# Unread bf16 products on TensorE between the score tiles of the second dense attention

**Profiler page.** How to read it: one execution, slowest core, us unless ns; L and a number is a source line. 1 busy time by engine, 2 the same in 40 slices (tenths; PEclk the granted TensorE clock), 3 DMA queues, 4 the chain that set the end, 5 groups by cost and what they waited for, 6 DMA issues and landing times. The chain is left out here.

```text
span 3953.4 us, 53230 instructions
## 1 busy us (share of the span) xinstructions
PE 3285.9 (83%) x19900; PEld 1438.2 (36%) x19900; DVE 2653.6 (67%) x4256; ACT 2497.0 (63%) x4197; POOL 1411.1 (36%) x1418
## 2 busy tenths in 40 slices
PE   7999999999977777777777898889887999677776
PEld 4665222222211111111111566456654466323333
DVE  5236899999666656666566677467766423478887
ACT  2212777778889989899897676367643423325554
POOL 0530782010110120010000898189820443408886
PEclk9999999999978888888888999999998999888887
DMA  4121231110111000110000111011102021480001
GB/s 138 39 71 48 56 52 34 22 30 18 31 37 17 17 17 17 20 28 1 17 1 13 29 37 37 20 29 37 37 26 67 28 70 42 63 101 0 1 18 26
DMA packets 139703, 137.32 MB, mean 35 GB/s; under 512 B 41864, under 2 KB 104372, under 8 KB 139444
## 3 DMA queue, kind: packets, MB, share of 16 engines
q1 hardware_dynamic: 130420, 115.94, 13.5%
q0 software_dynamic: 8192, 16.79, 1.8%
q10 hardware_dynamic: 832, 1.18, 0.2%
HBM read 64.90 MB, written 33.82 MB: 25 GB/s over the span
## 5 line engine op out<-in xcount | busy, mean ns | idle before, releaser
L512 PE MATMUL PS<-t 50*128 50x512 bf16 (+2 forms) x3072 | 784.0, 429 | 288.1 <-ACT t L680 241.8
L680 ACT ACTIVATE t<-PS 128x1536 f32<-128x1536 f32 (+1 forms) x704 | 931.5, 1442 | 80.7 <-PE PS L512 74.5
L831 DVE TENSOR_TENSOR t<-t 128x1536 f32<-128x1536 f32 (+1 forms) x352 | 580.0, 1718 | 113.2 <-ACT t L680 113.1
L738 DVE TENSOR_REDUCE t<-PS 128x1 f32<-128x1024 f32 x512 | 603.0, 1219 | 46.2 <-PE PS L504 39.6
L660 ACT ACTIVATE t<-PS 128x512 f32<-128x512 f32 x1024 | 529.7, 607 | 128.8 <-PE PS L512 128.1
L597 PE MATMUL PS<-t 128*9 128x512 f32 x4096 | 574.9, 635 | 3.7 <-DVE t L831 1.5
L512 PEld LDWEIGHTS PS<-t 50*128 50x128 bf16 (+2 forms) x3072 | 156.2, 97 | 1063.2 <-ACT t L680 692.2
L1992 POOL TENSOR_TENSOR t<-t 128x512 f32<-128x512 f32 x128 | 159.9, 1270 | 561.9 <-ACT t L1854 560.5
L504 PE MATMUL PS<-t 48*128 48x512 bf16 x1024 | 339.7, 388 | 8.0 <-DVE t L738 5.4
L1312 POOL DMA_INDIRECT scr<-t x128 | 126.5, 988 | 300.4 <-DVE t L1303 137.1
L1881 ACT ACTIVATE t<-PS,t 128x128 f32<-128x128 f32 x512 | 179.9, 379 | 23.9 <-DVE t L1953 23.9
(11 more groups left out here) (382 smaller groups left out, 6155.4 us busy)
## 6 DMA issues: line engine op xcount, KB each, us to landing
t<-scr SPq DMA_DIRECT2D x384, 64.0 KB
t<-t SPq DMA_DIRECT2D x128, 128.0 KB, 2.3
scr<-t SPq DMA_DIRECT2D x96, 128.0 KB, 1.8
t<-t SPq DMA_DIRECT2D x16, 512.0 KB, 11.6
scr<-t SPq DMA_DIRECT2D x2, 2560.0 KB
t<-scr SPq DMA_DIRECT2D x16, 320.0 KB, 4.0
scr<-t SPq DMA_DIRECT2D x16, 320.0 KB, 2.7
t<-t SPq DMA_DIRECT2D x68, 32.0 KB, 2.0
```

Of the source, the lines that this page charges most:

```text
L512: return e.op.matmul(PS[:, bk, :], Kx[p // 4 % 2][lo:lo + rows, j, kb * 128:kb * 128 + 128], Qx[p // 4 % 2][lo:lo + rows, j, hf * 512:hf * ...
L680: e.op.activation(dst, PS[:, bk:bk + nu, :], ACT.Sigmoid if gated(p, ps) else ACT.Exp, scale=S8).then_inc(*(AC if ps else PW).up((what, *i)))
L738: e.op.tensor_reduce(MX[p % 2][:, side, qc:qc + 1], PS[:, b0:b0 + 2, :].rearrange("p a n -> p (a n)"), AX, ALU.max).then_inc(*DV.up(("max" ...
L831: e.op.tensor_tensor(o, o, SGM[(11 * p + t) % 3][:, 0:nu, :], ALU.mult).then_inc(*DG.up((p, t)))
```

**Old kernel.**

| what | before |
|---|---|
| time, median of 3 runs | 3959.18 us (3956.35 to 3963.55) |
| profiled execution, time | 3955.51 us |
| its span | 3953.4 us |
| PE busy | 3285.9 us (83%), 19900 products |
| ACT busy | 2497.0 us (63%) |
| DVE busy | 2653.6 us (67%) |
| mean granted clock of TensorE | 0.904 |
| granted clock, 40 slices of the span | 9999999999978888888888999999998999888887 |
| ACT busy, 40 slices | 2212777778889989899897676367643423325554 |
| L680 ACT, the tiles' activations | x704, 931.5 us busy, 80.7 us idle before |
| L831 DVE, the gating multiply | x352, 580.0 us busy, 113.2 us idle before |

**Computes.**

```python
x = (sequence - mean) / jnp.sqrt(var + EPS) * ln_gamma + ln_beta
q = _split_heads(x @ Wq.T + bq)
k = _split_heads(x @ Wk.T + bk)
v = _split_heads(x @ Wv.T + bv)
scale = HEAD_DIM ** 0.5
scores = jnp.einsum('bhqd,bhkd->bhqk', q, k) / scale
scores = jax.nn.sigmoid(scores - mu) * jnp.exp(scores)
scores = scores / jnp.sum(scores, axis=-1, keepdims=True)
out = jnp.einsum('bhqk,bhkd->bhqd', scores, v)
...
return out @ Wo.T + bo
```

**Change tried.** A function `unread` is added. It issues one product of the identity's f32 memory read as bf16: 128 rows, 128 columns of weights and 512 columns that are the 256 bf16 columns taken twice, written to the first bank of the tile. The score product of the tile, with start=True, overwrites that bank right after it, so nobody reads the result. In each pass one such product stands ahead of tiles 9, 11, 13, 14 and 15, four ahead of tile 12, none ahead of tile 10, and in pass 0 one stands ahead of each of tiles 0 to 8 too. That is 9 in each of 32 passes and 9 more in the first, 297 in all.

```diff
+
+                    def unread(bk):
+                        ones = ident[:].bitcast(BF16)
+                        e.op.matmul(PS[:, bk, :].rearrange("p (a n) -> p a n", a=2), ones[:, 0:128],
+                                    ones.unsqueeze(1).broadcast_to([128, 2, 256]), start=True, stop=True)
...
                             rows_in(e, p)
                             if gated(p, ps):
                                 e.wait_ge(ONES, ("ones", p // 4 % 2))
+                            at = 11 * ps + t
+                            for _ in range(4 if at == 12 else 1 if at in (9, 11, 13, 14, 15) or at < 9 and p == 0
+                                           else 0):
+                                unread(bk)
                             for x in range(nu):
                                 y = u0 + x
                                 last = score(bk + x, p, y // 4, y % 2, y // 2 % 2, KG if gated(p, ps) else KS)
```

**Forecast.** ScalarE was taken to set the pace of the second dense attention, with VectorE's multiply close behind. Gains of 7 to 8 us less 5 us given back made -2 to -3 us: 3956 us, range 3944 to 3963.

**After the run.** New time over old: 1.0025, so close to no change.

| what | before | after |
|---|---|---|
| time, median | 3959.51 us (3956.35 to 3964.06, 10 runs) | 3970.16 us (3962.51 to 3975.64, 10 runs) |
| ratio | | 1.0025, 95% interval 1.0014 to 1.0035 |
| profiled execution, its span | 3955.51 us, 3953.4 us | 3963.79 us, 3961.7 us |
| PE busy, products | 3285.9 us, 19900 | 3333.0 us, 20197 |
| mean granted clock of TensorE | 0.904 | 0.923 |

The kernel is slower by 10.6 us by the medians (ratio 1.0025), although TensorE's clock is higher. The activation of the tiles is L689 after (L680 before), the gating multiply L840 (L831), and the unread product is L518.

What follows compares the result with a forecast made beforehand.

Steps and rivals of the forecast that it cites:

- VectorE hides ScalarE's wait: Plain passes of the second dense attention: VectorE's multiply holds the eleventh tile to 14.84 us, so the 1.22 us wait is free.
- the clock would stay at 1.00 in most passes: Second dense attention: nine more products, four in the idle gap, hold TensorE's clock; the 1.22 us waits go.
- about 0.2 us ahead of the tenth tile: Cost in the second dense attention: an unread product ahead of that tile, about 0.2 us in nine passes.
- The gain in the passes with projections: Second dense attention: 0.6 to 1.1 us in about six value projection passes, about 1 us in three output ones: 7 to 8 us.
- 1 us for each pass with an output projection: Second dense attention: a gain of about 1 us for each of three such passes, whose wait is longer.
- The late handshake: Cost in the second dense attention: ScalarE's handshake with VectorE comes late, about 0.15 us in each of 20 passes.

**Why the prediction was wrong.**

The change made the kernel slower by 10.6 us (ratio 1.0025, 1.0014 to 1.0035), where 3956 us, 3 us less than before, had been forecast, with a range that ended at 3963 us. The main cause: the higher clock gains nothing where most unread products stand, since VectorE's gating multiply sets the length of those passes. The 19 passes that had been 31.7 to 31.9 us long took 603.67 us together after, against 603.02 before, so nothing pays for what the change costs elsewhere. In the profiled executions the attention took 7.1 us more: 3.0 us in pass 0 (2.25 of them in its first half, where TensorE at its lower clock became the pace), 4.0 us in the passes with an output projection (8, 16 and 24) and those ahead of two of them (7 and 15), 0.9 us in passes 1, 9 and 17 and 0.65 us in the 19, less 1.5 us gained in the three with a value projection. Another 4.5 us lie behind the attention. The time in the first half pass is shown to be the unread products' own; for the rest it is shown where it lies, and its cause is in part argued. Without the products of passes 0, 8, 16 and 24 the kernel was 4.0 us above the one before (ratio 1.0010, 1.0001 to 1.0019) instead of 10.6. With products only in 20 passes away from the sequence changes it took as long as before (ratio 0.9997, 0.9983 to 1.0010).

**That VectorE hides ScalarE's wait was right.** The prediction worked out that the eleventh gated tile can't start before 14.84 us, because VectorE takes 1.67 us for each tile and three buffers lie between it and ScalarE, so that the 1.22 us wait on TensorE is free. After, with the clock at 1.00 through a whole pass, the tile started at 15.02 us and the pass took 31.70 us, to the hundredth what it took before with the clock at 0.84 on average. ScalarE's waits on TensorE fell by 11.0 us in the middle of the attention and those on VectorE rose by 10.1 us. The test of it is the shorter multiply: with two of three banks gated, a pass with the clock held took 30.17 us and one with the clock fallen 31.50, and the same unread products turned from a loss of 10.6 us into a gain of 14.6 us (medians 3945.43 and 3930.79 us, the second of four executions). Of the 9.55 us that the attention gained in those traces, only 4 us came in the three plain passes that held their clock, and 8.35 us in the three with an output projection, which held it as well; pass 0 and its first half gave 4.3 us back.

**That the clock would stay at 1.00 in most passes was wrong.** It held through 5 of 32. In most others it fell 4 to 7 us behind the table load instead of 0 to 3.5 and stayed down for 3 to 7 us instead of 10. One product of 0.39 us per tile and four in the table load put the fall off rather than away. The mean granted clock of the attention rose from 0.83 to 0.91. In plain passes the error cost little, as they don't depend on the clock. Where a projection stands it cost the gain: of the three passes with a value projection the one that held its clock gained 1.13 us, as much as had been forecast for such a pass, and the other two 0.37 us together. The Trainium skill, "TensorE: Matmul & The Clock Gate", section "What's actually happening", says that activity releases the lower clock, and that the window in which activity is watched runs freely and isn't reset when a kernel starts. The second part fits that, in one execution of the kernel before, passes of equal work have the fall at places from 0 to 3 us behind the load; that a second execution has it at the same places in the same passes, it doesn't by itself explain. In the first half pass TensorE was busy for 16.01 of 17.27 us at a clock of 0.50 throughout, which the first part would not lead one to expect.

**The term "about 0.2 us ahead of the tenth tile" had the right size, and the term for the first pass was missing.** The wait ahead of that tile rose from 0.57 to 0.79 us where it exists. But nine products stand ahead of the first nine tiles of pass 0, where the clock is 1.2 GHz, and the sum never priced them. At that clock three scores and an unread product take 1.51 us against ScalarE's 1.36, and the half pass went from 15.02 to 17.27 us; without the nine it took 15.45 us, with them alone 16.85. What they cost the whole kernel is less certain. Without those nine the change measured 1.0015 of the kernel before, 4.0 us less by the ratios, 1.35 us less by the attention in the traces. The nine alone measured 1.0003, an interval (0.9994 to 1.0012) that holds nothing too, and in that trace 1.3 us of the half pass came back in pass 1.

**The gain in the passes with projections, put at 7 to 8 us, was the step that failed most.** The prediction took one pass with a value projection, subtracted VectorE's bound and multiplied; its 1 us for each pass with an output projection rests on no row that it shows. It counted six passes with a value projection, and there are three: they gave 33.74 to 33.25 us, 33.31 to 33.43 us and, where the clock held, 33.62 to 32.49 us, 1.5 us in all. The three with an output projection went from 40.02, 37.10 and 37.60 to 38.56, 39.63 and 38.72 us, 2.2 us more instead of 3 us less. The change moved the places where the clock falls, and these passes depend on them. Even with no unread product in them these passes ran from 37.1 to 40.1 us in the traces of differing kernels, and the first two of them 37.1 to 37.3 when the clock didn't fall late, that is 13 us or more behind the table load, and 39.9 to 40.1 when it did. Passes 7 and 15 show the same: pass 15 took 33.20 us before and 34.77 us with a late fall, both with the same 136 products and none of them unread; pass 7, with a late fall after the change, went from 33.20 to 35.03 us. So passes this long come with a late fall of the clock even where no unread product stands in them; how much of their loss is the products' own time stays open, as no run moved a fall by itself.

**The late handshake, put at 0.15 us in each of 20 passes (3 us), cost next to nothing:** most plain passes stayed at 31.70 us, and the 19 together took 0.65 us more.

**The prediction looked at the attention alone.** Behind it, in unchanged code, the profiled execution took 4.5 us more, with the same number of products busy for 4.7 us longer. That is more than the traces of one kernel scatter: two of the kernel before gave 1805.65 and 1805.69 us, the change and the change without its first nine products 1810.17 and 1810.08, and the kernel without products in the four passes 1810.85, though its attention was within 1.0 us of before. Counted in windows of 1 us, TensorE's clock was at its lower level for the worth of 363 us there before and 377 us after, and the falls lie at other places of the same program. The sum of low time is not the whole of it: the second execution of the kernel before had some 370 us and the same length. That the changed stage shifts these falls is what the traces suggest; no run moved them alone, so it is argued and not shown. Nor do traces and runs agree everywhere: the trace with products in the plain passes alone is 10.1 us longer in these two parts, while its ratio is 0.9997.

**What to carry to other kernels.**

Before paying for a higher TensorE clock, ask of each wait on TensorE which limit stands right behind it: here a 1.22 us wait was free, because VectorE's chain of 8 x 1.67 us ended at the same moment, and only when the multiply was made shorter did a held clock make such a pass shorter. Put filler products only where another engine is the pace by more than their time at the lower clock: 1.51 us per tile against 1.36 turned the first half pass over. Compare pass by pass, and the unchanged part behind as well: one pass of a kind, multiplied, forecast a gain of 7 to 8 us in passes that together lost 0.7 us, and products that only put the fall of the clock off can move it to a place where it costs more.

**What the runs showed of the hardware.**

- TensorE stayed at a granted clock of 0.50 for a whole half pass of 17.27 us while its products, about a quarter of them with all 128 rows, kept it busy for 16.01 us.
- Two executions of one kernel repeated 1054 us of attention within 0.1 us and 1805 us behind it within 0.04 us, the places where the clock falls almost all alike, while the part ahead differed by 3.25 us.
- The same pass with the same 136 products took 33.20 us at a mean granted clock of 0.85 and 34.77 us at 0.80, where the clock fell a second time 17 us behind the table load.
- Two kernels that differ in nine products of 0.61 us took 1810.17 and 1810.08 us behind the attention, and the kernels with the full multiply and without unread products behind pass 0 1805.7 to 1807.9 us: in these single traces unchanged code differs in length with what runs ahead of it, by up to 5 us in 1806.
